# TensorE turns the identity during its waits in five stages of an attention and feed-forward kernel

**Profiler page.** The page is one execution under the profiler, slowest core; times in us unless marked ns, Lnnn a source line. Parts: engine busy times, 40 slices in busy tenths (PEclk is TensorE's granted clock), DMA queues, the critical chain, the costliest instruction groups (busy, mean ns, idle before and its releaser), DMA issues. The chain is left out here.

```text
span 685.0 us, 14718 instructions
## 1 busy us (share of the span) xinstructions
PE 558.4 (82%) x5314; PEld 475.3 (69%) x5314; DVE 365.9 (53%) x1116; ACT 370.5 (54%) x872; POOL 150.5 (22%) x231
## 2 busy tenths in 40 slices
PE   2788999999768159999999967579999999746646
PEld 1677888887646149999999956467878788535525
DVE  2677666666734711141231104389776676547794
ACT  1588787878733013323323222278888877664553
POOL 2032444343144151111121015501122222000000
PEclk9999999999976669999999986779999999967887
DMA  6321111111029675555555225210111110000001
GB/s 154 127 70 68 48 46 48 47 47 47 2 94 350 239 270 174 202 164 178 197 165 191 102 67 172 59 41 2 47 47 46 48 47 2 1 2 1 0 1 54
DMA packets 33497, 62.79 MB, mean 92 GB/s; under 512 B 4130, under 2 KB 24435, under 8 KB 33300
## 3 DMA queue, kind: packets, MB, share of 16 engines
q1 hardware_dynamic: 28756, 47.05, 20.9%
q0 software_dynamic: 2928, 10.75, 5.4%
q10 hardware_dynamic: 1744, 4.06, 1.5%
HBM read 51.11 MB, written 10.75 MB: 90 GB/s over the span
## 5 line engine op out<-in xcount | busy, mean ns | idle before, releaser
L1284 ACT ACTIVATE ex_h_t<-ex_h,b_e 128x128 f32<-128x128 f32 x168 | 47.9, 368 | 127.6 <-PE ex_h L1540 127.6
L889 PEld LDWEIGHTS a_ring<-ident,a_e 112*125 112x125 f32 x768 | 91.0, 193 | 22.8 <-issue 12.9
L889 PE MATMUL a_ring<-ident,a_e 112*125 112x112 f32 x768 | 102.6, 285 | 5.2 <-ACT a_e L481 5.1
L489 ACT ACTIVATE a_et<-a_ring 125x448 f32<-125x448 f32 x128 | 62.7, 541 | 46.5 <-PE a_ring L889 46.5
L1540 PE MATMUL ex_h<-ex_xg_t,w_s 128*128 128x128 f32 x672 | 79.9, 278 | 0.0
L655 DVE TENSOR_REDUCE a_mx<-a_s 112x2 f32<-112x750 f32 x64 | 59.7, 933 | 36.2 <-PE a_s L880 36.2
L662 DVE CUSTOM_DVE_ANT_0 a_e<-a_s,a_mask 112x375 f32<-112x375 f32 x128 | 65.4, 543 | 25.0 <-issue 13.9
L1540 PEld LDWEIGHTS ex_h<-ex_xg_t,w_s 128*128 128x128 f32 x672 | 78.3, 195 | 0.1
L1559 PE MATMUL ex_y<-w_all,ex_h_t 128*128 x336 | 75.9, 379 | 0.0
L481 ACT ACTIVATE a_e<-a_e,a_shift 112x375 f32<-112x375 f32 x128 | 69.1, 600 | 6.3 <-DVE a_shift L667 5.2
L1559 PEld LDWEIGHTS ex_y<-w_all,ex_h_t 128*128 128x128 f32 x336 | 62.3, 190 | 7.6
(11 more groups left out here) (278 smaller groups left out, 809.1 us busy)
## 6 DMA issues: line engine op xcount, KB each, us to landing
w_s<-in_L_ffn_W SPq DMA_DIRECT2D x18, 1024.0 KB, 5.5
w_all<-in_L_ffn_W SPq DMA_DIRECT2D x8, 1024.0 KB, 12.3
ct_dram<-a_ct SPq DMA_DIRECT2D x8, 752.0 KB, 4.4
a_ct<-ct_dram POOLq DMA_DIRECT2D x8, 752.0 KB
w_s<-in_L_ffn_W ACTq DMA_DIRECT2D x3, 1024.0 KB, 10.9
a_ctx<-in_ctx SPq DMA_DIRECT2D x8, 375.0 KB
y_slots<-ex_y_sb SPq DMA_DIRECT2D x21, 128.0 KB, 1.7
w_ud<-in_L_ffn_w SPq DMA_DIRECT2D x2, 1024.0 KB, 7.8
```

The lines of the kernel that those rows point to most:

```text
L489: a.activation(et[:, t % 2, kc], bank("et", t, kc)[0:KP, 0:4 * S], ACT.Copy)\
L889: last = nc.tensor.transpose(bank("et", t, kc)[0:KP, r * S:(r + 1) * S], es[:, t % 2, r, kc * KP:(kc + 1) * KP], ident[0:S, 0:S])
L1284: last = a.activation(h_t[:, i % 2, f], hb[i % 2][:, f * 128:(f + 1) * 128], ACT.Gelu, bias=b1_e[:, i % 2, f:f + 1])
```

**Timings so far.**

| what | number |
| --- | --- |
| span of the profiled execution; its own time | 685.0 us; 686.72 us |
| TensorE matmul; VectorE; ScalarE; GpSimd busy | 558.4; 365.9; 370.5; 150.5 us |
| head of the first attention layer: first matmul; first scores | 13.61 us; 29.97 us |
| routing: first transposes; last projections begin; rank matmul | 199.41; 217.45; 231.55 us |
| first tile's transposes; first up | 248.74; 250.45 us |
| head of the second attention layer: first transposes; first scores | 410.34; 441.85 us |
| last stage: turning of the 32 blocks of weights (8, 12, 8, 4) | 1.94, 2.77, 1.39, 0.60 us from 603.41 us |
| granted clock at 200 to 215, 230 to 250, 410 to 415, 615 to 625 us | 0.50 in each |
| granted clock at 255 to 260, 460 to 465, 630 to 635 us | 1.00 in each |
| waits of TensorE: for the biases' row, for the chosen experts, for the first gather, for xn of the second layer, for xr of the last stage | 13.6, 10.4, 7.9, 5.2, 7.7 us |

**Reference program.**

```python
x = x + _L0_xattn_ref(_layernorm(x, axis=-1), ctx_1024, ...)   # softmax attention with biases
x = x + _L0_ffn_ref(_layernorm(x, axis=-1), ...)                # 8 experts, 2 for each token
x = x + _L1_xattn_ref(_layernorm(x, axis=-1), ctx_1024, ..., mask)
x = x + _L1_ffn_ref(_layernorm(x, axis=-1), ...)                # quantized up, convolution, SiLU, down
...
        # _L0_ffn_ref: routing by hyperbolic distance to the centroids
        dist = jnp.arccosh(arg)
        top_v, top_i = jax.lax.top_k(-dist / math.sqrt(CURVATURE), TOP_K)
        top_w = jax.nn.softmax(top_v, axis=-1)
```

**Modification.** A helper, `keep_busy`, lets TensorE transpose the 128 by 128 identity n times into the first 128 columns of a PSUM bank that holds nothing at that time; nobody reads the result, and the transposes wait for no semaphore of their own. It is called in the head of the first attention layer (40, 5, 8), in that of the second (12, 20, 8), between the steps of routing (3, 4, 3, 3, 3, 3, 4), ahead of the first gathered tile (32) and ahead of the first turned batches of the last stage (24). Nothing else is changed.

```diff
@@ -111,6 +111,12 @@
                     eng.wait_ge(s, n[0])
                 return link
             return bind
+
+
+        def keep_busy(bank, n):
+
+            for _ in range(n):
+                nc.tensor.transpose(bank[:, 0:128], ident[:], ident[:])
 
 
         def attention_layer(tag, scale, sources, transposed, x_from, bias_q, bias_kv, bias_out, mask):
@@ -931,10 +937,13 @@
                                     [(wr[:, 0, 3, k], wr[:, 1, 3, k]) for k in range(DC)]).then_inc(is_filled("y", b), 1)
 
                         if first:
+                            keep_busy(s, 40)
                             biases()
                             context(0, 0)
                             context(0, 1)
+                            keep_busy(s, 5)
                         else:
+                            keep_busy(s, 12)
                             weight(1)
                             weight(0)
                         wait_weight(0, 1)
@@ -948,9 +957,11 @@
                             values(0, 1)
                             keys(1, 0)
                             keys(1, 1)
+                            keep_busy(s, 20)
                         turned_x(0, 0)
                         turned_x(0, 1)
                         wait_weight(1, 0)
+                        keep_busy(s, 8)
                         queries(0, 0)
                         queries(0, 1)
                         if first:
@@ -1480,13 +1491,18 @@
                                                         stop=k == 1)
                             last.then_inc(y_ps, 1)
 
+                        keep_busy(wide4[3], 3)
                         turned_x(0)
+                        keep_busy(wide4[3], 4)
                         pe.wait_ge(cen_sc, 1)
                         for c in range(DC):
                             last = nc.tensor.transpose(tb[0][:, c * E:(c + 1) * E], cen_c[:, c * 128:(c + 1) * 128], ident[0:E, 0:E])
                         last.then_inc(cen_ps, 1)
+                        keep_busy(wide4[3], 3)
                         for b in range(1, 4):
                             turned_x(b)
+                            if b < 3:
+                                keep_busy(wide4[3], 3)
                         pe.wait_ge(wp_out, 1)
                         pe.wait_ge(cen_out, 3)
                         for k in range(DC):
@@ -1495,10 +1511,12 @@
                                                  start=m == 0, stop=m == 1)
                         for m in range(DC):
                             nc.tensor.matmul(tb[1][0:S, 48:48 + E], bp_t[:, m], cen_t[:, m], start=m == 0, stop=m == 1)
+                        keep_busy(tb[0], 3)
                         pe.wait_ge(cen_sqd, 1)
                         for m in range(DC):
                             last = nc.tensor.matmul(tb[1][0:S, 32:32 + E], ones[:, 0:S], cen_t2[:, m], start=m == 0, stop=m == 1)
                         last.then_inc(fold_ps, 1)
+                        keep_busy(tb[0], 4)
                         pe.wait_ge(fold_out, 1)
                         for b in range(B):
                             projected(b)
@@ -1561,6 +1579,7 @@
                             last.then_inc(e_ps, 1)
 
                         pe.wait_ge(source_out, 1)
+                        keep_busy(hb[1], 32)
                         turn(0)
                         turn(1)
                         up(0)
@@ -1916,6 +1935,7 @@
 
                         for q in range(8):
                             weight(q)
+                        keep_busy(pt, 24)
                         turned(0)
                         pe.wait_ge(wt_out, 8)
                         for j in range(FC):
```

**After the run.** New time over old: 0.9934, so faster.

The kernel now takes 678.95 us, the median of 13 runs, against 682.3 us of the kernel before in 13 runs beside them. The ratio is 0.9934 (95% interval 0.9911 to 0.9957), which is 4.5 us of 682.3 (2.9 to 6.1 us). The forecast was 671 us with a range from 665 to 678 us: the direction holds, the size does not. One run of 706.53 us, at a mean granted clock of 0.80 where the others have 0.92 to 0.94, is left out of the ratio. The profiled execution of the change is the slowest of the other twelve (673.19 to 679.71 us), so its rows may show more lost clock than its median run has.

What follows compares the result with a forecast made beforehand. The prediction took TensorE mostly to wait, with its work between waits on the path at half speed. Gains of 2.5 (first head), 2 (routing), 2 (first gathers), 4 (second head) and 1 us (last stage) sum to 11.5: 671 us, range 665 to 678.

Steps and rivals of the forecast that it cites:

- Routing, 2 us forecast: Between the steps of routing: projections at full clock and the fold save some 5 us, fillers cost about 2.5 us, net 2 us.
- The gain of some 5 us: Routing: projections of 2.10 us would cost about 1.05 us, four of them and the fold saving some 5 us.
- The cost of 2.5 us for fillers in short gaps: Routing: gaps are 0.24 to 0.66 us, three half-speed fillers cost 0.7 us, so fillers add about 2.5 us to the path.
- First gathers, 2 us forecast: First gathered tiles: 32 fillers fit the 7.90 us wait; first up 3.74 instead of 5.17 us, transposes 0.3 us less each.
- First head, 2.5 us forecast: First attention layer's head: keys 1.5 us, context and bias matmuls some 2 us, half of the latter hidden by VectorE's order and loads.
- Second head, 4 us forecast: Second attention layer's head: queries 1.6 us, transposes of x 0.8 us, keys and values some 3 us, a third hidden behind VectorE.
- some 2 us net from keys and values: Second attention layer's head: keys and values gain some 3 us, a third of it hidden behind VectorE.
- Last stage, 1 us forecast: Last stage, first turned batches: a gain of only 1 us, since VectorE soon bounds the stage.
- The way to a slower kernel: Routing, before queries, behind contexts: clock stays low, 180-odd fillers of 0.24 us delay work, 688 us; slower by over 1%: 0.06.

**Why the prediction was wrong.**

**The main cause.** The forecast was 671 us from gains of 11.5 us; the kernel took 678.95 us against 682.3 us before, a ratio of 0.9934 (0.9911 to 0.9957). The step that failed says that the fillers (the added transposes) keep the clock up until the work behind the wait begins. The forecast wrote, for the wait of 7.90 us ahead of the first gathered rows, that 32 fillers fit into it, and went on as if the clock were up at the end of it; it asked whether fillers are too long, and not whether they are too short. At full clock a filler takes 0.116 us (24 in 2.78 us). In routing, where x is projected on the centroids to choose the experts, three of them ended 1.31 us before GpSimd's squared centroids came. The granted clock was 0.94 in the 3 us with the fillers, 0.63 in the 3 us with the wait and 0.50, its lower level, in the next 4 us, and the projections ran at 1.97 us for four matmuls. With 14 instead of 3 in this one wait, and nothing else changed, the clock stayed at 1.00, the projections took 1.09 us, routing 29.05 us instead of 32.01, and the kernel 673.61 us, a ratio of 0.9862 (0.9836 to 0.9888) to the kernel before, whose interval lies clear of that of the change. Of that further fall of some 5 us in the medians, 3 us are seen in routing; the rest is not explained. What the change did gain, 4.5 us by the ratio, lies by the traces mostly in the heads of the two attention layers (1.1 to 1.9 us behind turned x in the second, some 0.5 us net in the first) and, where the clock happens to hold, at the gathers (1.6 and 2.1 us in two traces with 32 fillers there; 0.2 us in that of the change). Of the other terms, the gathers failed in the same way in that trace, the first head lost the clock again further on, and in the last stage VectorE bounds the step; each is taken below.

That this wait had the room was in the trace of before:

```profile
208.83 0.20 POOL L1186 TENSOR_TENSOR cen_t<-cen_t 128x16 f32<-128x16 f32 x1
209.08 0.91 PE L1500 MATMUL ex_t<-cen_t,ones 128*112 128x8 f32 x4 [0.39 <-POOL cen_t L1186]
```

GpSimd's part ended at 209.03 us there, behind its other instructions, so that a TensorE that came sooner would wait longer. The prediction listed the gaps of before, 0.24 to 0.66 us, and took them for the gaps after.

**Routing, 2 us forecast.** It was 0.1 us. The sum had two terms. The gain of some 5 us was too high but of the right kind: 3 us came once the wait was filled. The cost of 2.5 us for fillers in short gaps did not appear: from the first transposes to the products with the centroids it was 6.80 us before and 6.62 to 6.95 us in the six traces with 16 fillers between. In that of the change the second and third batches of x were turned 0.25 and 0.31 us later, the fourth no later than before.

**First gathers, 2 us forecast.** From the first matmul after the choice of experts to the up (the experts' first product) of the second tile, the trace of the change is only 0.18 us shorter. The 32 fillers left 1.20 us, and the second tile's rows came 1.08 us after the first tile's transposes; the first tile's up took 4.90 us. With 44 fillers it took 3.74 us, the full-speed figure of the forecast, in both kernels that had them. With 32 it took 3.74 us in two other traces and 6.29 us in a third, where the rows came 2.63 us after the fillers. The size of the gain (1.43 us on the first up) was right; that the fillers secure it was not.

**First head, 2.5 us forecast.** The 40 fillers ended at 8.85 us and the biases began at 13.40 us; they took 1.86 us, at half speed as before. The keys did gain (4.10 to 2.77 us), and the first scores came 1.88 us sooner. Then 1.4 us were lost at the values of the second batch: behind a wait of 1.85 us for GpSimd they ran at half speed. The busy times and granted clock (third figure from the end) of the change, there:

```profile
35.00:37.00 2.00, 0.39 (x4) 0.21 (x2) 1.97 (x3) 1.57 (x4) 1.92 (x3) 1.00 0.00 0
37.00:40.00 3.00, 2.75 (x12) 2.62 (x12) 2.33 (x10) 1.04 (x2) 0.69 (x3) 0.52 0.66 237
```

And of the kernel before, behind the same wait, about 2 us later in its span:

```profile
37.00:39.00 2.00, 0.48 (x5) 0.30 (x3) 1.95 (x3) 1.65 (x4) 1.92 (x3) 1.00 0.00 0
39.00:42.00 3.00, 2.66 (x27) 2.27 (x28) 2.66 (x11) 1.65 (x4) 0.69 (x3) 1.00 0.65 235
```

The wait is the same (1.86 us before), the clock is not. All five traces with fillers in the first head lose this time (16.75 to 16.90 us from the first to the fourth scores), all three without them don't (15.39 to 15.40 us). The change without these fillers took 679.66 us, a ratio of 0.9956 (0.9933 to 0.9979): 0.7 us by the medians and 1.5 us by the ratios, whose intervals overlap, so the first head's gain is not told apart from nothing. The Trainium skill says, in "TensorE: Matmul & The Clock Gate" under "What's actually happening", that the gate judges activity in a window that runs freely and doesn't start with the kernel. By that rule the same wait can fall on either side of a judgement when it comes 2 us sooner, and the traces agree as far as the clock was 0.52 in one and 1.00 in the other behind equal waits. That the shift is the reason was not tried by itself, and why all five lost and none of the three did stays open.

**Second head, 4 us forecast.** The transposes of x and the queries gained as said: from turned x (the start of these transposes) to the first scores 7.92 us in both traces without fillers there, 6.04 us in that of the change. Even here the fillers end 3.0 us before VectorE's normalized x comes, and in three of the six traces with these fillers the clock fell around that time and left 6.81 to 6.87 us. Ahead of turned x the forecast of some 2 us net from keys and values can't be seen: the stretch from the end of the experts took 29.91 and 27.22 us without fillers and 26.63 to 28.40 us with them, since the loads end the waits there and the clock is lost and won at other points. The fillers of this head alone gave 680.2 us, a ratio of 0.9965 (0.9946 to 0.9984); all the others together 678.98 us, 0.995 (0.9929 to 0.9971).

**Last stage, 1 us forecast.** Nothing came. The 24 fillers ended 5.76 us before VectorE's batches. And where 68 fillers held the clock the batches were turned in 0.98 us instead of 1.75, but the wait for VectorE behind them grew by the same 0.77 us; what the following up won in one of two such kernels was gone by the end. So here it is VectorE, and not the clock, that bounds the step. The Trainium skill has the general case, in "TensorE: Matmul & The Clock Gate" under "HAM oscillation — how this bites in real kernels": long waits between bursts of matmuls lose the clock each time, and each burst pays anew. The trace of the change agrees in the wait of 5.76 us, where the granted clock went from 1.00 to 0.50.

**What held.** Transposes of the identity do raise the clock (in the change from 0.50 at 240 to 242 us to 1.00 at 246 to 248, with the 32 at the gathers), and where the work came in time it ran at the figures that the forecast had read from the steady part: 3.74 us for the first up, 1.09 us for the projections. The way to a slower kernel, by fillers (172, not 180-odd) that run into the work behind them, is seen only in the 0.25 and 0.31 us above, which did not last.

**What stays open.** The kernel with the longer run in routing alone gained some 2 us beyond what its own stretch shows. In its profiled execution the gathers are 1.95 us faster than in that of the change, with the same fillers, and the second layer from its third scores on 1.6 us (150.56 and 152.13 us to the first matmul of the last stage). The profiled execution of the change is the slowest of the twelve counted. Whether the rest follows from the shorter routing, or from the execution that was profiled, was not settled. With the two other runs of fillers longer as well (44 and 68), the kernel took 672.52 us, a ratio of 0.9855 (0.9829 to 0.9880), which is no more than with the one in routing as far as the intervals tell.

**What to carry to other kernels.**

Count a run of fillers against the wait that will be there after the change, in its own measured time (here 0.116 us each), and let it reach up to the instruction that it is for: eleven more transposes of 0.12 us in one wait made a stage 3 us shorter. Before that, ask what bounds the step behind the wait: where TensorE's faster work only lengthens its next wait for VectorE, as in the last stage here, a full clock is worth nothing. And compare several executions before a gain from the clock is put down to a place, since a wait of 1 to 3 us here lost it in some and not in others.

**What the runs showed of the hardware that was not expected.**

- In all four traces with three fillers ahead of the squared centroids the wait behind them was 1.26 to 1.31 us, the clock fell inside it, and four projections took 1.97 us and not 1.09. In the change TensorE had been busy for the whole 3 us before (204 to 207 us, clock 0.94).
- A wait of about 1.2 us, with another behind it, was enough for half speed in the first up of one trace (4.90 us), while 1.15 and 1.17 us in another left it at full speed (3.74 us).
- The same wait in the first layer (1.85 us in the change, 1.86 us before) was followed by 1.4 us of loss in all five traces with fillers in the first head, where it came sooner, and by none in the three others.
- In the change the granted clock is given as 1.00 from 9 to 13 us, with TensorE idle, and as 0.50 from 14 to 20 us, with TensorE working: it fell as the work began (0.54 from 13.2 to 13.4 us), and the biases took 1.86 us. In two other traces, behind waits of 4.03 and 3.55 us, they took 1.05 us. Before its first fall the figure says little: it is 1.00 also from 4 to 6 us, where 12 fillers ran, as against 18 from 6 to 8 us.
- Fillers that stood in gaps shorter than themselves cost routing next to nothing (6.80 us without them, 6.62 to 6.95 us with them over the same steps).
